# Three unread products a step in TensorE's idle time, in a fused GRU and Runge-Kutta scan

### Which function is being tuned?

```python
def cell(h, x):                                   # GRU
    gi = x @ W_ih + b_ih
    gh = h @ W_hh + b_hh
    r = sigmoid(i_r + h_r); z = sigmoid(i_z + h_z)
    n = tanh(i_n + r * h_n)
    h_new = (1.0 - z) * n + z * h
...
def _derivative(q, p, drive, coupling, bias):
    i_couple = jnp.tanh(q) @ coupling.T
    dq = q - q ** 3 / 3.0 - p + drive + i_couple + bias
    dp = EPSILON * (q + ALPHA - BETA * p)
    return (dq, dp)
...
dq1, dp1 = _derivative(q, p, drive, coupling, bias)
dq2, dp2 = _derivative(q + 0.5 * DT * dq1, p + 0.5 * DT * dp1, drive, coupling, bias)
dq3, dp3 = _derivative(q + 0.5 * DT * dq2, p + 0.5 * DT * dp2, drive, coupling, bias)
dq4, dp4 = _derivative(q + DT * dq3, p + DT * dp3, drive, coupling, bias)
q_next = q + DT / 6.0 * (dq1 + 2 * dq2 + 2 * dq3 + dq4)     # clipped, as p_next
...
x = x + gru(cond, x)
x = x + rk4_scan(cond, cond, x)
```

### What was edited?

In every loop step from `i = 3` to `i = 30`, three products are added, whose results nobody reads: 128 columns at the end of TensorE's work in stage 0, 128 at the end of stage 1, and 448 in stage 3, between the coupling products and the update gate's products of `h`. They write columns 64 and up of the update gate's PSUM bank, beside the columns that are in use. The moving operand and the weights are tiles that lie in SBUF. No wait or signal is added.

```diff
@@ -434,6 +434,11 @@
             pe.wait_ge(g0_h1, 1)
             h_part(ps_r, r_cols, (1,))
             h_part(ps_h, n_cols, (1,))
+
+            def keep_busy(ps, columns):
+
+                pe.matmul(ps[:, W : W + columns], whh1[:, 0, 0:P], wih1[:, 0, 0:columns], start=False, stop=True,
+                          skip_group_check=True)
 
             def reset_and_candidate_of_h(i):
 
@@ -500,12 +505,15 @@
                         if s == 0:
                             reset_of_x(i)
                             update_of_x(i, halves=(0,))
+                            keep_busy(ps_z, 2 * W)
                         if s == 1:
                             update_of_x(i, halves=(1,))
                             candidate_of_x(i)
+                            keep_busy(ps_z, 2 * W)
                         if s == 2:
                             reset_and_candidate_of_h(i)
                         if s == 3:
+                            keep_busy(ps_z, 7 * W)
                             update_of_h()
 
             steps(body)
```

### Where does the old version spend its time?

How to read it: one execution, slowest core, us unless ns; L and a number is a source line. 1 busy time by engine, 2 the same in 40 slices (tenths; PEclk the granted TensorE clock), 3 DMA queues, 4 the chain that set the end, 5 groups by cost and what they waited for, 6 DMA issues and landing times.

```text
span 161.5 us, 10698 instructions
## 1 busy us (share of the span) xinstructions
PE 135.7 (84%) x4098; PEld 124.0 (77%) x4098; DVE 150.1 (93%) x944; ACT 113.5 (70%) x635; POOL 81.7 (51%) x262
## 2 busy tenths in 40 slices
PE   0179899999999999999989999999999999999542
PEld 0169788898888888888878888898888888898441
DVE  0599999999999999999999999999999999999973
ACT  3694877677776877677776867677776867676650
POOL 5005465565655555565646555565656554555440
PEclk9999969755955865685595576558558556755955
DMA  4954000000010000000000000000000000000000
GB/s 114 307 150 173 8 4 20 6 8 18 4 22 6 20 0 20 6 8 19 6 22 4 16 6 20 4 7 21 6 20 4 22 4 20 6 2 20 4 18 16
DMA packets 6642, 4.71 MB, mean 29 GB/s; under 512 B 4544, under 2 KB 6336, under 8 KB 6592
## 3 DMA queue, kind: packets, MB, share of 16 engines
q1 hardware_dynamic: 6448, 3.87, 8.5%
q10 hardware_dynamic: 144, 0.16, 0.3%
HBM read 2.98 MB, written 1.05 MB: 25 GB/s over the span
## 4 chain that ended last, share of the span: by engine, by line
PE 51%; DVE 22%; ACT 17%; issue 5%; DMA 3%; SPq 1%; DVEq 0%
PE ps_c_first L321 20%; PE ps_c_other L321 11%; ACT t L526 10%; DVE ps_q_odd L683 7%; PE ps_i L321 6%; PE ps_z L321 5%; DVE ps_q_even L683 5%; ACT sp L516 5%; PE ps_r L321 4%; DMA whh<-whh_dram 3%; DVE p L886 3%; DVE cub L683 2%; ACT sq L529 2%; DVE whh L683 1%; PE ps_h L327 1%
## 5 line engine op out<-in xcount | busy, mean ns | idle before, releaser
L321 PE MATMUL ps_c_first<-t,cp 128*128 128x32 bf16 (+1 forms) x768 | 35.0, 187 | 11.0 <-ACT t L526 10.0
L321 PEld LDWEIGHTS ps_c_first<-t,cp 128*128 128x128 f16 x768 | 28.2, 103 | 17.0 <-ACT t L526 13.9
L321 PE MATMUL ps_c_other<-t,cp 128*128 128x32 bf16 (+1 forms) x768 | 34.7, 188 | 3.6 <-ACT t L526 2.3
L321 PEld LDWEIGHTS ps_c_other<-t,cp 128*128 128x128 f16 x768 | 28.1, 104 | 8.6 <-ACT t L526 4.8
L687 DVE TENSOR_TENSOR t<-t 128x64 f16<-128x64 f32 x128 | 28.8, 225 | 2.3 <-ACT t L526 0.7
L244 POOL TENSOR_TENSOR base_d<-sp,drive 128x64 f32<-128x64 f32 x62 | 18.6, 321 | 23.0 <-DVE t L687 23.0
L321 PE MATMUL ps_z<-xhl,wih 128*128 128x32 f16 x384 | 19.5, 184 | 5.6 <-DVE xhl L712 5.6
L526 ACT ACTIVATE t<-ps_q_odd 128x64 f32<-128x64 f32 x64 | 14.3, 224 | 13.8 <-DVE ps_q_odd L683 11.9
L516 ACT ACTIVATE sp<-p 128x64 f32<-128x64 f32 x64 | 15.7, 247 | 9.8 <-DVE p L886 9.7
L321 PE MATMUL ps_r<-h,whh 128*128 128x32 f16 x384 | 20.4, 187 | 0.5 <-DVE whh L683 0.4
L249 POOL TENSOR_TENSOR base_q<-sq,base_d 128x64 f32<-128x64 f32 x62 | 19.9, 320 | 0.9 <-DVE t L687 0.9
(11 more groups left out here) (106 smaller groups left out, 396.5 us busy)
## 6 DMA issues: line engine op xcount, KB each, us to landing
out_dram<-outb SPq DMA_DIRECT2D x15, 64.0 KB, 1.6
x<-x_dram SPq DMA_DIRECT2D x1, 896.0 KB, 4.4
whh<-whh_dram SPq DMA_DIRECT2D x3, 256.0 KB, 4.7
wih<-wih_dram SPq DMA_DIRECT2D x2, 256.0 KB, 4.8
wih<-wih_dram SPq DMA_DIRECT2D x2, 128.0 KB, 3.1
coup<-coup_dram SPq DMA_DIRECT2D x1, 256.0 KB, 4.9
small<-small_dram ACTq DMA_DIRECT2D x1, 161.0 KB, 3.3
x<-x_dram SPq DMA_DIRECT2D x1, 64.0 KB, 4.4
```

Of the source, the lines that this page charges most:

```text
L321: return pe.matmul(ps[:, half * B : (half + 1) * B], w[:, k, tile * P : (tile + 1) * P], mov, start=start, stop=True, skip_group_check=True)
```

### What were the times without the change?

| | before |
|---|---|
| time, median of 3 runs | 163.14 us (162.97 to 163.49) |
| the profiled execution: time, span | 163.23 us, 161.5 us |
| TensorE matmul busy | 135.7 us (84%), 4098 instructions |
| VectorE busy | 150.1 us (93%) |
| ScalarE busy | 113.5 us (70%) |
| GpSimd busy | 81.7 us (51%) |
| mean granted TensorE clock | 0.678 of 2.4 GHz |
| granted clock by stretch | 26 to 30 us: 1.00; 31 to 40: 0.50; 41 to 43: 1.00; 45 to 54: 0.50; 55 to 57: 1.00; 59 to 67: 0.50; 68 to 71: 1.00; 73 to 80: 0.50 |
| chain that ended last | PE 51%, DVE 22%, ACT 17%, issue 5% |

### What was expected?

The prediction took a serial loop to bound the kernel, four times a step: coupling products, VectorE advance, ScalarE's tanh. With about nothing lost on the path and 1.1 us from the clock, 163.1 - 1.1 = 162.0 us, range 161.2 to 163.4.

### What happened to the run time?

Faster: a run takes 0.61% less time than it did.

| | before | after |
|---|---|---|
| time, median of 17 runs each | 163.14 us (162.51 to 164.04) | 162.26 us (161.41 to 162.83) |
| ratio after / before | | 0.9939, 95% interval 0.9924 to 0.9954 |
| profiled execution: time, span | 163.23 us, 161.5 us | 162.21 us, 160.5 us |
| mean granted TensorE clock | 0.678 | 0.960 |
| matmul instructions | 4098 | 4182 |

A forecast was written before the change was run, and what follows sets the result against it.

The forecast's parts named there:

- That the products fit: TensorE's idle ends of three stages: 0.19, 0.13 and 0.45 us free for 107, 107 and 373 ns at 1.2 GHz.
- The feared overrun of 0.03 us a step: Second stage: clock unchanged, product with weight load overruns its 0.13 us in each of 28 steps, 164.0 us; slower 0.12.
- What the clock is worth: Twelve coupling products: 0.02 us saved a stage, 0.08 us a step; 1.7 us over 28 steps if always held.
- How long the clock holds: TensorE's clock: 704 columns on top of 4,096 a step hold it up longer, for about two thirds, 1.1 us.
- the cost on the path: Serial loop: the three added products fit in TensorE's idle time and cost about nothing.

### Why was the prediction right in its time, and wrong in two of its steps?

**The main cause.** The three unread products keep TensorE's clock at 2.4 GHz: the mean granted clock rose from 0.678 to 0.960, and the time fell from 163.14 to 162.26 us. In the kernel before, it went up and down under the same repeating work, and the step of the loop took 4.55, 4.55 and 4.50 us in turn; at the higher clock it takes 4.48 us. With the products in the first half of the steps alone, the clock was 1.00 there and 0.61 behind it, the steps 4.48 us and then again 4.55, 4.55 and 4.50 us. With three products that were already there widened by the same columns and none added, the clock was 0.976 and the kernel took 161.46 us beside 163.24 us for the kernel before.

**That the products fit: right.** The prediction found 0.19, 0.13 and 0.45 us of TensorE's time free at the lower clock for products that need 107, 107 and 373 ns there. At the higher clock the product of the second stage is 0.10 us ahead of the coupling. With the two products of 128 columns alone there was a stretch at the lower clock, where the tighter one began 0.13 us before its coupling and the stage took 1.13 us, as without it. The feared overrun of 0.03 us a step did not come. The 448 columns at the lower clock are in one row, as 14 products of 32 in the kernel with 22 small products a step: they took 0.37 us, and the next coupling began 0.07 us after the gate products behind them were done.

**What the clock is worth: right in kind, slightly high.** The prediction took 0.02 us from each of four coupling groups, 0.08 us a step, on three quarters of 28 steps, which is 0.06 us on average and 1.7 us at most. The steps give 4.53 - 4.48 = 0.05 us on average, 1.4 to 1.5 us in all; the kernel with three existing products widened instead gained 1.78 us in its median and 1.5 us over the 30 steps of its trace. That a doubled clock brings so little is in the rows: at 1.2 GHz six products of 32 columns take 0.16 us, 27 ns each, at 2.4 GHz 0.15 us (0.45 for twelve against 0.30 for six), 25 ns each. The Trainium skill, page "TensorE: Matmul & The Clock Gate", section "Wait — 56ns, not 53.3ns?", says that matmuls never start closer than about 25 ns however few columns they have; the trace agrees.

**How long the clock holds: wrong step.** The prediction counted on two thirds of the gain, since it took the clock to be only partly held. It was held to 1.00 from 24.7 to 150.9 us, that is from the first step with added products to just behind the last. It was held for most of the time with less, too: with the three products cut to 32 columns, 96 columns a step, the mean clock was 0.902, and with the one product of 448 columns alone 0.958. The Trainium skill, same page, section "What's actually happening", says that the throttled state is the default and activity releases it; that the mean clock rose with added work in every one of these runs agrees.

**What the added instructions cost: the missing term.** The prediction put the cost on the path at about nothing and had no price for the instructions as such. TensorE stood still in mid-work with nothing to wait for that the profile shows: in the kernel after, once for 0.35 us inside the twelve coupling products, which made one step 4.93 us long instead of 4.49. With the same columns in 22 products a step, 616 added instead of 84, the kernel took 165.99 us beside 163.24 us for the kernel before, at a clock of 0.96, with nine such stops of 0.15 to 0.78 us. Against the kernel with widened products, which adds none, its 30 steps took 139.2 - 135.4 = 3.8 us more, and those of the kernel after 135.9 - 135.4 = 0.5 us more. That is about 6 ns for each added product in both, but the stops don't come so evenly: the trace with 28 added products (448 columns each) has none of them in the loop, and the trace with 56 (128 columns each) has three.

So 1.1 us were forecast and 0.88 us came, and that the two lie so close is partly luck, because two errors went against each other: the clock gave the whole of its gain instead of two thirds, and the added instructions took about 0.5 to 0.8 us back (0.5 in the loop by the traces; 162.26 against 161.46 us by the medians).

**What stays open.** The stops stand at every 256th instruction (below), but what TensorE waits for there was not found, nor what decides which of these places become stops. No kernel moved these places without adding products. Whether the clock in the run with three products of 32 columns was kept up by the columns or by the products as such was not told apart either.

### What carries over to other kernels?

Before you fill TensorE's idle time, work out what the higher clock is worth from two stretches of one trace at either clock: for products of 32 columns it was 25 against 27 ns, and 1% of the kernel. If you do fill it, widen products that are there rather than add new ones: the same 704 columns a step took the kernel to 161.46 us with no added product, to 162.26 us with three a step, and to 165.99 us with 22; one product of 448 columns a step took it to 161.71 us. In this kernel, added instructions in TensorE's idle time weren't free. Look for idle time that ended in "issue" in the middle of a group of products.

### What did the runs show of the hardware that was not expected?

**TensorE's stops stand at every 256th of its instructions.** With 4714 products TensorE runs 9428 instructions with its weight loads. The DMA queue for instructions grows with them: 32 packets and 0.52 MB in the kernel before (8196 instructions), and in the kernel after (8364) and the one with 22 products a step (9428):

```profile
q8 instruction: 33, 0.54, 1.4%
...
q8 instruction: 37, 0.61, 1.6%
```

Each of these packets has 16,384 bytes in the trace, one for about every 256 instructions (8196 / 256 = 32.0, 8364 / 256 = 32.7, 9428 / 256 = 36.8). Now count TensorE's rows in the trace from its start: weight loads, products, and its own semaphore instructions. In the kernel with 22 products a step the products after the nine stops have 1984, 2497, 3520, 4032, 5057, 5569, 6848, 8385 and 8640 rows ahead of them, each a multiple of 256 plus 192 or 193. The product after the stop of the kernel after has 6337, and so has the one after the small pause of the kernel before at 118.76 us; both are 24 x 256 + 193. The three stops with two products of 128 columns (5057, 5568, 7104) fall in the same place. The kernel with widened products has a stop there too (6848, 0.18 us at 125.84 us), among gate products, and its step took 4.48 us all the same. So all stops stand at one and the same place in each run of 256 instructions, the size of a packet, and they come in the kernel before as well; most of these places show no stop.

The Trainium skill, page "Runtime: NRT & Kernel Launch", section "Instruction fetch mechanics", says that instructions are loaded in blocks of 16 KiB, 256 of them, each fetched while the one before it is executed, and calls the cost of a boundary "mostly hidden". The blocks agree with these runs. The cost agrees in the kernel after, with one stop in 33 blocks, and less so in the kernel with 22 products a step, where nine places in about 37 stopped TensorE for 0.15 to 0.78 us; there the measurement decides.

That TensorE stops because a block comes late isn't shown. The packets took 0.9 to 1.5 us, and at every one of the nine stops the last packet had landed 1.3 to 1.5 us before TensorE went on, which is before the stop began; the next one started 1.1 to 1.2 us after it.

**The clock fell once at the end of a stop.** In the kernel with 22 products a step the clock was 1.00 up to the stop of 0.78 us and then fell (busy us and instructions of each engine, the clock, DMA share and GB/s):

```profile
135.00:137.00 2.00, 1.66 (x60) 1.55 (x57) 1.96 (x14) 1.30 (x8) 1.08 (x4) 1.00 0.00 0
137.00:138.00 1.00, 0.56 (x21) 0.56 (x22) 0.43 (x4) 0.16 (x2) 0.46 (x1) 0.72 0.30 66
138.00:139.00 1.00, 1.00 (x40) 0.98 (x36) 0.83 (x7) 0.79 (x6) 0.00 (x0) 0.50 0.08 16
```

TensorE was busy for only 0.56 us of the microsecond in which the clock went. That the stop brought the clock down isn't shown: at none of the other eight stops of this trace did it fall.
